# Moving silu, softplus and the dt projection of chunks 2 and 3 within the schedule of a fused scan block

### What does this kernel compute?

```python
x, z = split(layernorm(h) @ in_proj_w.T)
x = silu(conv4(x) + conv_b)
dt, B, C = split(x @ x_proj_w.T)
dt = softplus(dt @ dt_proj_w.T + dt_proj_b)
# the scan, over the 1024 tokens
hstate = exp(dt * A) * hstate + (dt * x) * B
y = sum_n(hstate * C) + x * D
out = y * silu(z) @ out_proj_w.T + residual
x = layernorm(h + out)
# feed-forward: mix three neighbours, nine paths (128 -> 32 -> 128), tanh scores, argmax, layernorm twice
```

### What was edited?

For chunks 2 and 3 alone, silu with the copy of the B, C and dt rows, and TensorE's projections behind it (PROJ_DBL, PROJ_DT), stand two half steps later. Softplus (PARTS) stands four later. GpSimd's product dt * x with the stores and replicated loads behind it (POOL_SOFT), and the projection and the copy of z, stand three later. The convolution (PROJ_XA, PROJ_XB) and the transposes stay. For these two chunks dt is projected into bank 0 instead of bank 1, where the output projection of the chunk two before goes next. No operation is added or taken away.

```diff
+APART = dict(SILU=2, XD=2, PROJ_DBL=2, PROJ_DT=2, PARTS=4, POOL_SOFT=3, PROJ_Z=3, Z_ACT=3)
+HOME = {("dt", 2): 0, ("dt", 3): 0}
+
+
 def before(c, name):
 
-    return 2 * W * c + BEFORE[name] + LATE * (c == 1 and name != "PROJ_B")
+    return 2 * W * c + BEFORE[name] + LATE * (c == 1 and name != "PROJ_B") + APART.get(name, 0) * (c in (2, 3))
...
             if (name, c) not in done and (name, c) not in (("x", 0), ("dt", 0)):
-                order.append((before(c, at), NC + i, c, name, c, BANK[name]))
+                order.append((before(c, at), NC + i, c, name, c, HOME.get((name, c), BANK[name])))
```

### What did one profiled run look like?

The page is one execution under the profiler, slowest core; times in us unless marked ns, Lnnn a source line. Parts: engine busy times, 40 slices in busy tenths (PEclk is TensorE's granted clock), DMA queues, the critical chain, the costliest instruction groups (busy, mean ns, idle before and its releaser), DMA issues. The chain is left out here.

```text
span 180.4 us, 2607 instructions; the slowest of 8 cores (175.5 to 180.4 us)
## 1 busy us (share of the span) xinstructions
PE 141.3 (78%) x774; PEld 87.0 (48%) x774; DVE 132.8 (74%) x237; ACT 130.4 (72%) x296; POOL 124.0 (69%) x101
## 2 busy tenths in 40 slices
PE   6899976999749299957099846998597998799760
PEld 2237863558426147525055622664172585467630
DVE  5186299587256999954999785999988789964423
ACT  3424898984798768698777999467977649847922
POOL 0309533698829979999999999999998948601000
PEclk9999996555975855999958996599957699957655
DMA  4700657389946891017894000366000001001010
GB/s 55 228 0 4 177 100 230 114 192 203 220 115 173 201 230 39 0 37 167 201 233 105 0 5 15 90 130 122 15 0 0 4 0 29 2 4 44 0 31 15
DMA packets 10000, 15.91 MB, mean 88 GB/s; under 512 B 2561, under 2 KB 7297, under 8 KB 9986
## 3 DMA queue, kind: packets, MB, share of 16 engines
q1 hardware_dynamic: 9986, 15.75, 37.1%
HBM read 13.15 MB, written 2.59 MB: 87 GB/s over the span
## 5 line engine op out<-in xcount | busy, mean ns | idle before, releaser
L1225 DVE TENSOR_TENSOR_SCAN st<-dec,st 128x996 f32<-128x996 f32 (+2 forms) x40 | 73.8, 1859 | 13.5 <-ACT dec L889 13.3
L1083 POOL TENSOR_TENSOR yc<-st,bc_rep 128x992 f32<-128x992 f32 (+2 forms) x39 | 69.5, 1791 | 17.4 <-DVE st L1225 17.4
L889 ACT ACTIVATE dec<-dt_rep,head 128x248 f32<-128x248 f32 (+2 forms) x156 | 59.1, 421 | 9.5 <-DVE st L1225 9.4
L1062 POOL TENSOR_TENSOR st<-du_rep,bc_rep 128x992 f32<-128x992 f32 (+2 forms) x18 | 35.4, 1965 | 0.0
L596 PE MATMUL by_bank<-yc,mid 128*32 128x248 f32 (+2 forms) x320 | 26.4, 420 | 5.4 <-POOL yc L1083 5.4
L1208 DVE TENSOR_TENSOR st<-du_rep,by_bank 128x992 f32<-128x992 f32 (+2 forms) x18 | 18.1, 1005 | 2.8 <-PE by_bank L580 1.7
L502 PE MATMUL bank<-ht,wcx 128*128 128x248 f32 (+1 forms) x64 | 17.4, 440 | 0.0
L596 PEld LDWEIGHTS by_bank<-yc,mid 128*32 128x32 f32 x320 | 7.6, 120 | 17.6 <-POOL yc L1083 9.9
L502 PEld LDWEIGHTS bank<-ht,wcx 128*128 128x128 f32 x64 | 14.2, 245 | 3.7 <-issue 1.6
L898 ACT ACTIVATE rs<-mv,eps 128x2 f32<-128x2 f32 (+2 forms) x14 | 4.1, 293 | 11.5 <-DVE mv L1158 6.1
L623 PE MATMUL bank<-head,x 128*128 128x128 f32 x8 | 2.2, 346 | 9.4 <-DVE x L1253 9.2
(11 more groups left out here) (170 smaller groups left out, 248.8 us busy)
## 6 DMA issues: line engine op xcount, KB each, us to landing
dt_rep<-dt_rows SPq DMA_DIRECT2D x24, 124.0 KB, 3.8
du_rep<-du_rows SPq DMA_DIRECT2D x24, 124.0 KB, 4.0
bc_rep<-bc_rows SPq DMA_DIRECT2D x12, 186.0 KB, 4.3
tail<-in_tail SPq DMA_DIRECT2D x1, 800.0 KB, 5.6
dt_rows<-dtv SPq DMA_DIRECT2D x6, 124.0 KB, 2.3
du_rows<-duv SPq DMA_DIRECT2D x6, 124.0 KB, 1.9
bc_rep<-bc_rows SPq DMA_DIRECT2D x4, 156.0 KB, 3.6
dt_rep<-dt_rows SPq DMA_DIRECT2D x8, 62.0 KB, 2.2
```

The lines of the kernel that those rows point to most:

```text
L889: last = activate(cols[:, j, 1:], times[:, j, :], ACT.Exp, scale=a_cols[:, J * k + j, n:n + 1])
L1062: tt(segments(s)[:, :, 1:], replicas(du_rep, c)[:, :, k, :], bc_of(c)[:, 0, n, :].unsqueeze(1).broadcast_to([P, J, CH[c]]), ALU.mult).then ...
L1083: tt(products_of(s), segments(s)[:, :, 1:], bc_of(c)[:, 1, n, :].unsqueeze(1).broadcast_to([P, J, CH[c]]), ALU.mult).then_inc(cmul_done, 1)
L1225: nc.vector.tensor_tensor_scan(states, dec[s % 2][:, 0:size], states, 0.0, ALU.mult, ALU.add).then_inc(scan_done, 1)
```

### What were the times without the change?

| | |
|---|---|
| time, median of 2 runs | 179.66 us (179.52 to 179.81) |
| the profiled execution's own time | 182.16 us |
| span of its slowest core (the others) | 180.4 us (175.5 to 179.1 us) |
| busy: TensorE, VectorE, ScalarE, GpSimd | 141.3, 132.8, 130.4, 124.0 us |
| 40 scans on VectorE (L1225) | 73.8 us busy, 13.5 us idle before them, 13.3 us of it ended by ScalarE's decays (L889) |
| 39 products with C on GpSimd (L1083) | 69.5 us busy, 17.4 us idle before them |
| 18 products with B on GpSimd (L1062) | 35.4 us busy |
| replicated loads of dt and of du, us from issue to landing | 3.8 and 4.0 |

### Did it help?

New time over old: 1.014, so slower.

| | before | after |
|---|---|---|
| median | 180.61 us (179.51 to 181.48, 10 runs) | 182.98 us (182.08 to 184.33, 11 runs) |
| ratio | 1 | 1.014 (1.0101 to 1.0179) |
| profiled execution: time, span of the slowest core | 182.16, 180.4 us | 182.78, 181.0 us |

What follows compares the result with a forecast made beforehand. Between 46 and 90 us the scans were taken to wait for ScalarE's close silu and softplus stops. Gains of 3 us (chunk 2) and about 0.5 us (chunk 3) gave 179.66 - 3.5 = 176.2 us, between 173.6 and 179.4.

Steps and rivals of the forecast that it cites:

- 3 us of gain from chunk 2: Scans around chunk 2's silu and softplus stops: 3 us of gain counted to reach the end, the rest becoming waits for GpSimd.
- 0.5 us from chunk 3: Chunk 3's stops: the same sums give about 2 us, of which about 0.5 us was counted to reach the end.
- The first stop: ScalarE's silu stop for chunk 2, waiting 3.37 us for the convolution: chunk 1's first scan starts about 4 us earlier.
- The softplus stop: Chunk 2's later softplus: VectorE has other work there, but most of its 2.5 us wait remains; about 3 us gain kept.
- du arriving late: Chunks 2 and 3: replicated loads slipping 3 us more lose the gain, about 182 us; slower by over 2% given 0.05.
- GpSimd would eat the lead: From 68 to 135 us GpSimd is busy 90% or more, so the rest of the scans' gain becomes waits for it.

### Why was the prediction wrong?

**The main cause.** The change cost 1.4% because it moved the projection and the copy of z along with the rest. Chunk 3's z then stood behind the token mixing of chunk 1 on TensorE, ScalarE waited 4.23 us at the copy of z (3.2 to 4.2 us on the eight cores), between the decays of units 20 and 21, and the next scan waited 4.48 us (4.0 in the mean of the cores). With the projection and the copy of z put back for chunks 2 and 3 and all else as changed, the kernel took 179.28 us, 0.989 of the kernel before. With z moved alone it took 185.59 us, 1.028 of it. With everything moved as in the change, but the mixing put behind z on TensorE, it took 179.88 us, 0.993.

**The step that failed: the move of z had no term.** The prediction's sum was 3 us of gain from chunk 2 and 0.5 us from chunk 3. It took silu and softplus, found where VectorE waited for them, and let everything else go along at no cost. z looked free, as it isn't needed until the gate a chunk later. But an operation that nobody is waiting for can still hold up an engine: what it costs is how long its engine stands at it, and that is set by what lies ahead of its producer. The diff and the old trace held all that was needed. The copy of z goes to half step 39 and its matmuls to half step 38, where TensorE's loop puts the mixing first. In the old timeline the mixing ran from 91.95 to 94.88 us, and the decays of unit 21 were made between 92.4 and 95.4 us. The missing term is 2.5% of the time, from 0.989 with z put back to 1.014 with z moved, or about 4.5 us. The forecast of 3.5 us of gain and the measured loss of 2.5 us (1.4%) lie 6 us apart: by these estimates from the ratios, 4.5 us are this term, and the other 1.6 us are gain that was counted too high.

**The first stop: right.** The prediction said that the first scan of chunk 1 starts about 4 us earlier and the next can follow near 51 us instead of 55.81. Measured on the slowest core of each trace, they started at 46.39 and 49.66 us, against 50.88 and 55.81. In the mean of the cores the second gained 4.1 us. ScalarE's wait for the convolution's matmuls shrank from 3.37 to 1.17 us, since decays were made in the meantime.

**The softplus stop: right in kind.** The prediction said that most of VectorE's wait of 2.5 us at chunk 2's softplus stays. A wait of 1.80 us did, but it moved from the scan to the normalisation, whose root stands behind softplus in ScalarE's program.

**How much lead there was: too high.** The prediction counted 3 us for chunk 2 and 0.5 us for chunk 3. In the mean of the cores the scans were 2.2 us ahead at unit 11, 1.0 us at unit 13, behind the copy of chunk 2's z, and 1.9 us at unit 20, just ahead of chunk 3's. The prediction read the waits from core 0, the slowest core, where unit 8 had waited 4.43 us; the mean of the cores is 2.35, and two cores had not waited there at all. That execution had also taken 182.16 us, while the gain was subtracted from a median of 179.66 us. By the same table 1.9 us of lead less the wait of 4.0 us leaves the scans 2.2 us behind at unit 21, within 0.1 us. Even the best variant, with z put back, gained 1.1%, about 1.9 us, not the 3.5 us (1.9%) forecast.

**The rivals.** The other side was expected from du arriving late. It didn't: the first load was issued at 61.76 us, and chunk 2's first product with du began at 68.95 us with no wait; chunk 3's, at 100.1 us, had none either. That GpSimd would eat the lead didn't show as the cause either: in the kernel with z put back the lead did reach the end (mean span of the cores 174.8 us against 176.8 us, time 1.1% lower).

**How far one trace stands for a kernel.** The time is that of the slowest of eight cores, and in one trace the spans of the cores lie 3 to 6 us apart. The traced execution of the kernel before was longer than all its timed ones (182.16 us against 178.68 to 182.04 us). With silu, the copy of the rows and the projections behind them moved alone, the traces put the last scan 2.1 us earlier, while the time was 1.0033 (0.9998 to 1.0069) of before: over the executions the mean span of the cores fell by only 0.4 us, and the slowest core lay 1.0 us further above that mean.

**What stays open.** With z late for chunk 2 alone the kernel took 0.998 of the time before, and with z late for neither chunk 0.989; where chunk 2's z costs that was not followed. Whether bank 0 for dt helps or hurts was not settled: with dt in bank 1 there are four runs (1.0135, 1.0016 to 1.0253), and TensorE's clock at the mixing was another in them.

### What carries over to other kernels?

When a group of operations is moved in an in-order schedule, check each consumer at its new place: which producer does it wait for, and what now stands ahead of that producer on its engine? The one with the most slack in its data can cost the most. And a lead is worth only what the next in-order wait leaves of it, so the trace should be read on to the first new wait, not only up to the place that was repaired. Before waits are read from one trace, set its execution's time and the mean span of its cores against those of the other executions.

### What did the hardware show?

Changing to another table on ScalarE cost 1.28 us and next to nothing more that the trace shows: in the changed kernel the load ran from 52.78 to 54.06 us right behind an Exp, and softplus began at 54.08. Wherever no engine was waited for around a load, it is 1.30 to 1.32 us from the end of one function to the start of the next in this trace. The Trainium skill, page "ScalarE: Activation LUTs", section "What ACT_TABLE_LOAD costs", gives about 1283 ns for the load and a further 1380 ns of drain for every switch to another set. The 1283 ns are the mean of the loads here; the drain does not show in this trace, and the measured 1.3 us from one function to the next decides.

The same six matmuls of the mixing took 2.93 us in the changed kernel and 1.53 us with z put back, each on the core that its page shows. The granted clock was 0.53 of full speed from 85 to 92 us in the first, almost all of it at the lower of the two levels (1.2 and 2.4 GHz), and 1.00 from 86 to 89 us in the second. So 1.4 us of the wait behind the mixing is clock. It isn't what the change cost: the kernel before also took 2.93 us for its mixing, and with z put back the other seven cores took 2.53 to 2.86 us.

What TensorE did before shows in the rows. On the slowest core of the changed kernel it did nothing from 80.2 to 85.8 us, ahead of the transpose and the mixing; the clock was granted at 0.50 from 81.3 us, and at 1.00 again only from 91.6 us, behind the mixing. With everything moved as in the change but dt left in bank 1, its slowest core had been at 0.50 since 74.2 us; a stand of 5.5 us ended at 84.0 us already, with the output projection, the clock was back at 1.00 from 87.8 us, and the mixing, at 90.5 us, had it all. On all eight cores of that trace the mixing took 1.53 us.
